# An index block issued earlier in the load queue, and the first high one hots ahead of the second low ones, in a counted embedding sum on eight cores

### What is the reference?

```python
# emb_tables [26, 12500, 64] f32, sparse_features [26, 2048, 50] int
dense_x = relu(relu(dense @ d_w1.T + d_b1) @ d_w2.T + d_b2)
pooled  = vmap(lambda tbl, idx: take(tbl, idx, axis=0).sum(axis=1))(emb_tables, sparse_features)
emb_x   = transpose(pooled, (1, 0, 2)).reshape(2048, 26 * 64)
features = concatenate([dense_x, emb_x], axis=1)
logits  = relu(relu(features @ o_w1.T + o_b1) @ o_w2.T + o_b2)      # [2048, 1]
```

### Which lines change?

In the queue of SyncE the index block that serves tables t + 2 and t + 3 is issued in the pass of an even table t, behind the third piece of table t's rows; before, it was issued one pass later, behind the fourth piece of the table then running. In VectorE's stream the low one hots of round 1 are made behind the high one hots of round 0 and their weighting, no longer ahead of them. No instruction is added or taken away.

```diff
--- before.py
+++ after.py
@@ -360,13 +360,13 @@
                     load_piece(PIECES * t)
                 not_ahead_of(base_step + 1)
                 load_piece(PIECES * (t - 1) + SPLITS)
-                if t % IDX_TABLES == 1 and t > 1 and (t + 1) // IDX_TABLES < IDX_LOADS:
-                    load_idx((t + 1) // IDX_TABLES)
                 if t < NS:
                     not_ahead_of(base_step + 4)
                     load_piece(PIECES * t + 1)
                     not_ahead_of(base_step + 8)
                     load_piece(PIECES * t + 2)
+                if t % IDX_TABLES == 0 and t // IDX_TABLES + 1 < IDX_LOADS:
+                    load_idx(t // IDX_TABLES + 1)
                 if t == 2:
                     sp.wait_ge(first_hidden_added, 1)
                     sp.dma_start(w_ends[:, :], ow2_in).then_inc(last_w_loaded, 16)
@@ -741,13 +741,15 @@
 
                 if r >= HOTS:
                     dve.wait_ge(slot_filled, ROUND_CHUNKS * (r - HOTS + 1))
-                if r + 1 < NS * ROUNDS:
+                if 0 < r < NS * ROUNDS - 1:
                     low_one_hots(r + 1)
                 if ahead:
                     split_low(t + 1)
                 high_one_hots(r)
                 if not cast_round(r):
                     weight_second(r)
+                if r == 0:
+                    low_one_hots(1)
                 while pieces < NS * SPLITS and piece_due(split_piece(pieces)) < ROUND_CHUNKS * (r + 1):
                     take_rest(pieces)
                     pieces += 1
```

### What did one profiled run look like?

How to read it: one execution, slowest core, us unless ns; L and a number is a source line. 1 busy time by engine, 2 the same in 40 slices (tenths; PEclk the granted TensorE clock), 3 DMA queues, 4 the chain that set the end, 5 groups by cost and what they waited for, 6 DMA issues and landing times.

```text
span 698.2 us, 15399 instructions; the slowest of 8 cores (686.0 to 698.2 us)
## 1 busy us (share of the span) xinstructions
PE 601.3 (86%) x5950; PEld 497.7 (71%) x5950; DVE 597.8 (86%) x374; ACT 587.5 (84%) x445; POOL 518.6 (74%) x303
## 2 busy tenths in 40 slices
PE   1879997898998997988799899889899889889987
PEld 1667876677777786786687777767867768768765
DVE  8899978988888897987997899799989898999923
ACT  3889996898897898989889799789889789999950
POOL 8888887877777986975777888698788698798000
PEclk9989998999998999999999899899999999999999
DMA  5276785776676667686677577587667587677620
GB/s 165 75 186 155 205 223 144 199 189 183 169 192 190 176 180 196 173 199 192 164 204 211 127 198 201 155 204 186 199 189 175 162 218 182 185 202 199 187 86 0
DMA packets 54936, 122.65 MB, mean 176 GB/s; under 512 B 31911, under 2 KB 33809, under 8 KB 54866
## 3 DMA queue, kind: packets, MB, share of 16 engines
q1 hardware_dynamic: 19410, 85.69, 39.9%
q0 software_dynamic: 33648, 34.28, 25.1%
q10 hardware_dynamic: 1808, 1.71, 0.9%
HBM read 94.04 MB, written 0.00 MB: 135 GB/s over the span
## 4 chain that ended last, share of the span: by engine, by line
PE 38%; issue 17%; DMA 14%; DVE 13%; ACT 13%; POOL 4%; SPq 0%; DVEq 0%; ACTq 0%; POOLq 0%
PE acc L482 17%; ACT counts L637 11%; PE slots L460 11%; DMA idx<-pair_idx 8%; PE acc L486 6%; DMA hot_low<-hot_low 6%; DVE hot_high L683 6%; PE hidden L528 4%; DVE hot_low L683 3%; POOL bag_part L423 3%; ACT planes L607 2%; DVE planes L713 1%; DVE planes L726 1%; POOL hot_low L432 1%; PE turned L513 1%
## 5 line engine op out<-in xcount | busy, mean ns | idle before, releaser
L637 ACT ACTIVATE counts<-slots 128x1568 fp32r<-128x1568 uint8 x384 | 544.0, 1495 | 81.8 <-PE slots L460 74.7
L423 POOL DMA_INDIRECT bag_part<-tables,bag_idx_sb x200 | 454.1, 2270 | 54.9 <-issue 53.2
L482 PE MATMUL acc<-counts,planes 128*128 128x256 f32 x2016 | 323.9, 303 | 8.7 <-DVE planes L726 6.4
L460 PE MATMUL slots<-hot_low,hot_high 115*128 115x98 bf16 x3072 | 217.5, 215 | 82.0 <-ACT counts L637 31.1
L482 PEld LDWEIGHTS acc<-counts,planes 128*128 128x128 f32 x2016 | 270.7, 198 | 12.1 <-issue 12.1
L460 PEld LDWEIGHTS slots<-hot_low,hot_high 115*128 115x128 bf16 x3072 | 164.6, 101 | 150.8 <-issue 139.2
L683 DVE TENSOR_TENSOR hot_high<-iota,high 114x4096 f16<-114x4096 uint16 x96 | 219.2, 2284 | 0.0
L683 DVE TENSOR_TENSOR hot_low<-iota,low 114x3136 f16<-114x3136 uint16 x96 | 171.6, 1789 | 29.7 <-PE slots L460 20.2
L726 DVE TENSOR_TENSOR planes<-raw,planes 128x1792 fp32r<-128x1792 f32 x72 | 145.8, 2025 | 22.7 <-ACT planes L607 17.7
L432 POOL DMA_DIRECT2D hot_low<-hot_low x88 | 78.6, 893 | 81.6 <-DVE hot_low L683 79.1
L486 PE MATMUL acc<-counts,raw 128*64 128x256 f32 x672 | 92.5, 386 | 0.0
(11 more groups left out here) (36 smaller groups left out, 52.3 us busy)
## 6 DMA issues: line engine op xcount, KB each, us to landing
raw<-tables SPq DMA_DIRECT2D x72, 896.0 KB
hot_low<-hot_low POOLq DMA_DIRECT2D x88, 306.2 KB
raw<-tables SPq DMA_DIRECT2D x24, 448.0 KB
w<-ow_counted SPq DMA_DIRECT2D x24, 256.0 KB
bag_part<-tables,bag_idx_sb POOLq DMA_INDIRECT x200
idx<-pair_idx SPq DMA_DIRECT2D x12, 114.0 KB
raw<-dw_t ACTq DMA_DIRECT2D x1, 1024.0 KB, 8.9
w<-dense_t ACTq DMA_DIRECT2D x1, 512.0 KB, 6.7
```

Source lines behind the costliest of these rows:

```text
L423: pool.indirect_dma_start(bag_part[:, i, j * D:(j + 1) * D], None, all_rows, bass.IndirectOffsetOnAxis(ap=bag_idx[:, n:n + 1], axis=0), co ...
L460: last = pe.matmul(slots[:, step % SLOTS, i * STRIDE:i * STRIDE + LOW], hot_high[0:K1, r % HOTS, pair // 2, :, pair % 2], hot_low[0:K1, r ...
L482: mm = pe.matmul(acc[:, 0:NB], planes[:, split % RING, first + r, :, :].rearrange("p s d -> p (s d)").bitcast(F32R), counted_row(t, a, r). ...
L637: act.activation(stored(t, k).bitcast(F32R).rearrange("p a r (i s) -> p a r i s", s=2), src, ACT.Copy) \
```

### How fast was the old version?

| what | value |
|---|---|
| median of 3 runs | 705.19 us (698.97 to 709.57) |
| the profiled execution | 699.75 us, span of its slowest core (7) 698.2 us |
| spans of the 8 cores | 686.0 to 698.2 us |
| mean granted clock, core 0 and core 7 | 0.984 and 0.965 |
| busy: PE, DVE, ACT, POOL | 601.3, 597.8, 587.5, 518.6 us |
| chain that ended last, by engine | PE 38%, issue 17%, DMA 14%, DVE 13%, ACT 13% |
| in it, index transfers and cast transfers | 8% and 6% |
| PE slots (L460) waiting for ACT counts (L637) | 31.1 us, 34 times |
| index block, from issue to the split that waits | 153.08 to 161.15 us in one table |

### What was expected?

No engine was taken to dominate (TensorE 86%, VectorE 86%, ScalarE 84% busy); who is late in a table counts. 705 us less 18 for the index wait and 1 for the start gave 686 us, range 676 to 698.

### What happened to the run time?

Change in run time: -3.0%.

The kernel takes 682.14 us (median of 4 runs, 678.65 to 682.52) against 702.2 us before in the same comparison: the ratio is 0.970 (95% interval 0.966 to 0.974). In a second comparison the change gave 0.966 (0.962 to 0.971). Some executions of these kernels run at a lower granted clock and take longer; the ratios leave them out and the medians do not, so a ratio is not exactly the quotient of two medians.

What follows compares the result with a forecast made beforehand.

Steps and rivals of the forecast that it cites:

- Step: who is late in the table: At the split into high digits VectorE, waiting 27.8 us for index blocks, is late; a sampled wait passes four fifths to TensorE.
- Step: how much comes back: Of VectorE's 27.8 us of waits for the index block, 60 to 80% come back, 17 to 22 us.
- The reserve: The part of the 27.8 us not counted as gain, as ScalarE and low one hots' cast limit some tables next.
- Step: how much earlier, and the queue: Index block issued 9 to 10 chunks earlier, beyond its 8 to 10 us landing; SyncE's queue is not held up.
- Step: the start: First high one hots made ahead of the second low ones: half of 3.53 us, cut to a gain of 1 us.

### Why was the prediction right, and where one term was off?

The forecast was 686 us from 705; measured were 682.1 us against 702.2 us, 20 us less where 19 were forecast.

**The main cause.** VectorE stood for the index block ahead of the high-digit split in ten tables, 22.9 us a core in the mean of the 8 cores, and that time passed on to TensorE. With the block issued 18.1 us ahead of its split in place of 8.1 us the wait fell to 0.3 us, and the mean span fell by 20.7 us (691.4 to 670.7): nine tenths of the wait. Shown three ways. With the block alone moved, the kernel took 676.1 us, a ratio of 0.964. With the block put ahead of the pieces of rows, another way to end the same wait, it took 675.9 us, a ratio of 0.967. With the block issued early but VectorE held 32 us at the same place by repeated splits, it took 711.6 us, a ratio of 1.015: the mean span grew by 32.9 us over the block alone, a microsecond for each microsecond.

**The cores point the same way without any run.** Waits for the index block (us) and spans in the profiled execution before, and spans after:

| core | 0 | 2 | 4 | 6 | 1 | 3 | 5 | 7 |
|---|---|---|---|---|---|---|---|---|
| index wait before | 13.8 | 18.0 | 21.2 | 17.0 | 29.6 | 25.8 | 30.1 | 27.8 |
| span before | 686.0 | 687.0 | 687.3 | 687.6 | 696.1 | 692.8 | 696.4 | 698.2 |
| span after | 669.6 | 671.0 | 666.8 | 680.5 | 664.2 | 665.4 | 671.2 | 676.8 |

The even cores waited 17.5 us in the mean and came down by 15.0 us; the odd ones waited 28.3 us and came down by 26.5 us. The core that waits longer was the later one before, and the 8.9 us by which the odd cores were later are gone after (they are 2.6 us earlier). This is a pointer and no proof: with the start alone changed, two cores with index waits of 20.1 and 19.2 us had spans of 687.8 and 700.1 us; the second one waited 9.4 us longer for casts.

**Step: who is late in the table.** The prediction took the wait of an engine that is busy 86% of the span as a loss of the whole kernel, because in the sampled table TensorE stood 2.21 us right behind VectorE's 2.78 us. That held. TensorE's wait for high one hots fell from 19.1 to 5.9 us in the mean of the cores. Busy shares could not have told this: all three engines stood near 85%.

**Step: how much comes back.** Forecast were 60 to 80% of core 7's 27.8 us. Core 7 came down by 21.4 us (77%), the mean of the cores by 90% of its wait. The reserve was held back for ScalarE and the casts. ScalarE's part of TensorE's waits did not grow (33.9 to 31.2 us), the casts' did (10.0 to 13.2 us). So the 60 to 80% was right for core 7 and low for the typical core. Of the 4 us between 686 and 682.1, 3 us are the kernel before itself, which took 702.2 us beside the change and 705 us in the runs that the forecast started from. That the last tenth is lost to the casts is an inference from these figures; no run here took the casts away.

**Step: how much earlier, and the queue.** The forecast was an issue 9 to 10 chunks earlier, half a table. Counted from the moment at which VectorE reaches the split, the block came 12.4 us earlier (18.1 us ahead in place of 8.1 less the 2.4 of waiting), about 8 chunks of 1.6 us, since the third piece in front of it waits for its own buffer; that was still more than needed, as a block issued 11.7 us ahead, with nothing in front, ended the wait too. The forecast also said that the queue isn't held up. The block must not overwrite digits that are still to be read, and SyncE's queue would stop there. Its wait on that count was 9.7 us, once, in the kernel after, and 8.4 us, once, before; both are the block issued at the start. So the new place adds no stop.

**Step: the start. This term was wrong.** 1 us was forecast for making the first high one hots ahead of the second low ones. TensorE's first matmul did start 2.0 us earlier (12.1 us for 14.1 us), but with this part alone the ratio was 1.003 (0.999 to 1.006), where a gain of 1 us is 0.9986, just outside the interval; the whole change and the block alone, on one chip, gave 0.966 and 0.968. The term was 1 us and measured as nothing. The prediction named the obstacle, the second round's digits, and still counted a rest. VectorE has the same operations to do for the second round in either order, and its last one starts at 18.10 us in place of 18.07 us; the first copy of table sums comes at 69.0 to 70.3 us on six cores and at 72.2 and 72.5 us on two, against 69.5 to 70.2 us before.

**The clock came along.** Most long stands of TensorE were soon followed by matmuls at half speed: in the kernel before, 42 of the 49 that lasted over 1.9 us. Core 7 there, by windows (columns: window, length, busy time and instructions of PE, PEld, DVE, ACT, POOL, granted clock, DMA share, GB/s):

```profile
214.00:219.00 5.00, 4.91 (x56) 4.57 (x52) 2.66 (x4) 5.00 (x5) 1.16 (x2) 1.00 0.73 218
219.00:221.00 2.00, 0.00 (x0) 0.00 (x0) 2.00 (x2) 0.92 (x1) 1.73 (x2) 1.00 0.44 113
221.00:223.00 2.00, 1.89 (x21) 1.82 (x22) 1.90 (x2) 1.25 (x1) 1.74 (x2) 0.80 0.30 51
223.00:229.00 6.00, 5.47 (x38) 5.09 (x36) 4.83 (x4) 3.19 (x3) 5.73 (x3) 0.50 0.57 164
```

TensorE does nothing from 219 to 221 us, waiting for high one hots, and from 223 to 229 us its granted clock is 0.50, the 1.2 GHz level; there a group of seven summing matmuls takes 1.83 us in place of 1.08 us. The kernel after over the same stretch of the span, on its slowest core:

```profile
214.00:235.00 21.00, 19.95 (x215) 16.58 (x213) 19.73 (x14) 19.93 (x15) 18.22 (x10) 1.00 0.64 165
```

The clock stays at 1.00. Not each stand has this effect: on core 0 of the kernel before TensorE stood 2.66 us up to 399.26 us, and from there to 411 us its granted clock was 1.00. Over the span the mean granted clock of the cores went from 0.976 to 0.983, and with the stand put back it was 0.965. The Trainium skill, "TensorE: Matmul & The Clock Gate", section "What's actually happening", says that the gate has a throttled state as its default and that activity releases it; the rows above agree in that the clock falls right behind the idle stretch and is back at 1.00 from 229 us on, with TensorE busy.

What share is clock can be estimated from TensorE's busy time for the same matmuls. The table with the wait and the next one, kernel before, core 7, same columns:

```profile
207.79:237.68 29.89, 25.96 (x244) 21.84 (x244) 24.30 (x16) 24.46 (x19) 22.64 (x13) 0.89 0.63 171
237.68:263.10 25.42, 23.47 (x244) 19.49 (x244) 24.12 (x16) 24.21 (x19) 21.14 (x13) 1.00 0.76 200
```

Of the 4.5 us by which the first is longer, 2.5 us are 244 matmuls that take longer, and 2.0 us are standing. Over the span, in the mean of the cores, the busy time of TensorE's 5950 matmuls fell from 595.7 to 591.9 us, so some 4 of the 20.7 us gained are clock. With the stand put back it rose from 589.1 us (block alone) to 601.6 us, 12.5 of the 32.9 us. Ends of matmuls are modelled in the profile, so these are estimates.

**Why the block was late.** It is 114 KB, and it was issued right behind pieces of 896 and 448 KB. Its first packet started 4.1 us after its issue and its last one ended at 7.1 us (medians of ten loads on each of 8 cores); VectorE's split followed about 0.8 us later. With the block put ahead of the pieces the first packet started at 1.3 us and the last one ended at 3.4 us. The Trainium skill, "DMA: Bandwidth & Descriptors", section "Queues, rings and completion order", states that each DMA engine consumes the descriptors of one issuer's ring in ring order, by which the small block is fetched behind the large pieces. The rows agree. The 3.7 us that the landing took less are more than the mean wait of 2.3 us a load (22.9 us over ten loads), so by this estimate taking the pieces out of its way would have ended most of the wait even at the old time of issue; that placement was not run, and the other traffic differs between the two places.

### What carries over to other kernels?

Where several engines are all near 85% busy, look for the wait that is followed at once by a stand of the engine behind it, in the same table, and compare cores: if the cores with the longer wait also have the longer span, the wait is probably paid for, and a run that puts the stand back at the same place shows whether it is. A small transfer with an early reader should be issued as soon as its buffer is free, ahead of large ones that have a wait of their own. A lead at the start is worth something only if the next thing on the critical engine also comes earlier; here the work for the second round ended at the same time, and of 2 us of lead no gain could be measured.

### What did the runs show that was not expected?

In the kernel after, 34 us lie between the first two copies of sums on the slowest core (70.19 and 104.54 us); on five of the other cores it is 25.4 to 25.6 us. The reason stands in the timeline of the slow one, core 6: TensorE waited for the cast transfer of the low one hots.

```profile
77.62 0.54 PE L460 MATMUL slots<-hot_low,hot_high 115*128 115x98 bf16 x8 [1.33 <-DMA hot_low<-hot_low]
...
84.94 0.53 PE L460 MATMUL slots<-hot_low,hot_high 115*128 115x98 bf16 x8 [1.95 <-DMA hot_low<-hot_low]
...
95.24 0.81 PE L460 MATMUL slots<-hot_low,hot_high 115*128 115x98 bf16 x8 [4.93 <-DMA hot_low<-hot_low]
```

The same slow stretch stood on one core with the block alone moved (70.18 to 104.79 us) and on some cores with the start alone changed (69.03 to 103.86 us), but on none in the profile of before. Over all kernels profiled here, more than 28 us lay between the first two copies on 7 of 24 cores where the first high one hots were made ahead of the second low ones (the change twice, the start alone once), and on 1 of 40 with the old order. Whether the new order brings the late casts on is open; the times show no difference. These three waits make 8.2 us on the core that set the span of 680.5 us. Why the casts are late on some cores in this stretch, the first in which casts run, was not tried.
